# Ten FFN weight pieces loaded at once into free buffers, their sums and quantisation rescheduled, and the first loads rearranged

**Trace summary.** The page is one execution under the profiler, slowest core; times in us unless marked ns, Lnnn a source line. Parts: engine busy times, 40 slices in busy tenths (PEclk is TensorE's granted clock), DMA queues, the critical chain, the costliest instruction groups (busy, mean ns, idle before and its releaser), DMA issues.

```text
span 1172.5 us, 20101 instructions; the slowest of 8 cores (1142.9 to 1172.5 us)
## 1 busy us (share of the span) xinstructions
PE 1099.2 (94%) x5662; PEld 519.1 (44%) x5662; DVE 777.1 (66%) x1187; ACT 488.8 (42%) x1096; POOL 376.8 (32%) x424
## 2 busy tenths in 40 slices
PE   4997886999989999989999999799999999999997
PEld 2443333444434555544444444455544444444443
DVE  4555674676665558896676664677788556656954
ACT  5645330232213775634444434799930004432000
POOL 0010003343432333321111113566535454442444
PEclk9999999999999999999999999999999999999999
DMA  9599949979998876758999968765435689443442
GB/s 252 129 218 221 238 70 207 199 142 187 236 199 167 234 148 145 180 101 167 190 207 194 194 135 189 207 136 108 127 132 175 208 186 266 76 108 104 171 167 90
DMA packets 86683, 199.63 MB, mean 170 GB/s; under 512 B 9776, under 2 KB 28208, under 8 KB 83760
## 3 DMA queue, kind: packets, MB, share of 16 engines
q0 software_dynamic: 27648, 67.12, 38.1%
q1 hardware_dynamic: 58928, 131.23, 35.5%
HBM read 234.98 MB, written 30.44 MB: 226 GB/s over the span
## 4 chain that ended last, share of the span: by engine, by line
PE 70%; DMA 18%; DVE 5%; issue 4%; SPq 3%; ACT 1%; POOL 1%; DVEq 0%; ACTq 0%; POOLq 0%
PE mm L968 27%; PE mm L1027 11%; PE sc L1027 8%; DMA R<-wf 6%; PE mm L1077 5%; PE sc L1077 5%; PE av L1027 4%; PE tr L1027 3%; DMA xn<-G 3%; PE tr L1077 3%; DMA KV<-x 2%; PE av L1077 2%; DMA G<-xr 2%; DMA KV<-wf 2%; SPq L675 1%
## 5 line engine op out<-in xcount | busy, mean ns | idle before, releaser
L968 PE MATMUL mm<-R,W 128*128 128x512 bf16 x2048 | 461.4, 383 | 17.8 <-ACT R L1650 12.3
L968 PEld LDWEIGHTS mm<-R,W 128*128 128x128 f16 x2048 | 198.1, 99 | 251.6 <-issue 31.3
L1027 PE MATMUL mm<-R,W 128*128 128x512 bf16 x544 | 122.1, 379 | 2.6 <-DVE E L1312 1.6
L1733 ACT ACTIVATE G<-sc,nmax 128x128 f16<-128x128 f32 x256 | 90.6, 366 | 59.0 <-DVE nmax L1392 59.0
L1847 POOL TENSOR_TENSOR G<-G,rsum 128x512 f16<-128x512 f16 x64 | 68.0, 1062 | 140.7 <-DVE rsum L1401 140.6
L1027 PE MATMUL sc<-R,W 128*128 128x512 bf16 x408 | 94.1, 385 | 7.2 <-ACT E L1665 7.2
L1879 POOL TENSOR_TENSOR KV<-KV,G 128x512 f32<-128x512 f32 x51 | 67.0, 1313 | 97.5 <-DVE G L1504 70.2
L1027 PEld LDWEIGHTS mm<-R,W 128*128 128x128 f16 x544 | 52.8, 98 | 66.2 <-issue 3.7
L1829 POOL DMA_DIRECT2D W<-wv x54 | 29.0, 537 | 140.6 <-PE mm L1027 51.0
L1829 POOL DMA_DIRECT2D W<-wk x52 | 28.0, 539 | 143.4 <-PE mm L968 47.2
L1077 PE MATMUL mm<-R,W 128*128 128x512 bf16 x320 | 72.3, 379 | 0.0
(11 more groups left out here) (198 smaller groups left out, 1664.9 us busy)
## 6 DMA issues: line engine op xcount, KB each, us to landing
KV<-xr SPq DMA_DIRECT2D x68, 256.0 KB, 5.0
KV<-x SPq DMA_DIRECT2D x16, 1024.0 KB, 19.6
W<-wq POOLq DMA_DIRECT2D x32, 512.0 KB, 9.9
W<-wo POOLq DMA_DIRECT2D x32, 512.0 KB, 7.0
G<-wf SPq DMA_DIRECT2D x29, 512.0 KB, 7.6
W<-wfq SPq DMA_DIRECT2D x28, 512.0 KB, 3.8
W<-wv POOLq DMA_DIRECT2D x54, 256.0 KB, 8.1
W<-wk POOLq DMA_DIRECT2D x52, 256.0 KB, 7.6
```

Of the source, the lines that this page charges most:

```text
L968: m = e.matmul(mm[mm_bank(n)][:], wt, mov, start=(c == 0), stop=(c == KC - 1))
L1027: last_ = e.matmul(bank, factor(h, r, kind)[:, c * 128:(c + 1) * 128], mov, start=(c == 0 and m in (1, 2, 5)), stop=(c == 7), skip_group_c ...
L1733: m = e.activation(Abuf[b % 3][:, j * 128:(j + 1) * 128], sc[b % 2][:, j * 128:(j + 1) * 128], AF.Exp, bias=nmax[:, n % 4, j:j + 1], accum ...
```

**Old kernel.**

| | us |
|---|---|
| median of 3 runs | 1175.73 |
| the profiled execution's own time | 1174.15 |
| its span, slowest core (core 2) | 1172.5 |
| the other cores' spans | 1142.9 to 1165.8 |
| TensorE busy | 1099.2 (94%) |
| VectorE, ScalarE, GpSimd busy | 777.1, 488.8, 376.8 |

**Task.**

```python
xn = layernorm(x)                      # 16384 tokens x 2048, fp32
q, k, v = xn @ wq.T, xn @ wk.T, xn @ wv.T   # 16 heads of 128; q and k get rope
scores = einsum('bshd,bstd->bsht', q, k) / sqrt(128)   # 16 heads of one token with each other
attn = softmax(scores) @ v             # per token, then @ wo.T
w_scale = max(mean(abs(weight)), 1e-6)                 # over the whole FFN weight
w_quant = clip(round(weight / w_scale), -1, 1)
a_scale = clip(max(abs(xn), axis=-1), 1e-8)
x_quant = clip(round(xn * 127 / a_scale), -127, 127)
out = x + attn + (x_quant @ w_quant.T) * w_scale * a_scale / 127
```

**Patch.** Ten pieces instead of eight are summed in the first q projection. They get ten buffers of their own (eight in R2, and BA and BB) and are all loaded right behind x tile 7, where before a piece was loaded into one of two buffers behind each x tile from 8 on. The key stage then sums six pieces instead of eight, the value stage ten instead of twelve, and the second half's q stage six instead of four. The weight's mean is taken at slot 15 of that stage instead of 10; VectorE quantises four pieces instead of eight, and ScalarE's share begins at the first group of the second half's key stage. x tiles 0 and 1 are loaded in two halves of 1024 columns with a semaphore for the first half. The three constants (identities and mask) go from the SyncE queue to ScalarE's, under one semaphore. The loads of two residual tiles are moved behind two loads of mixed values.

```diff
--- before.py
+++ after.py
@@ -217,16 +217,16 @@
 
 
 
-NSOON, NKEYS, NEARLY = 8, 16, 28
-SUM_AT = [first(0, SQ) + 10 + 2 * p for p in range(NSOON)]
-SUM_AT += [first(0, SK) + 12 + 5 * p for p in range(NKEYS - NSOON)]
-SUM_AT += [first(0, SV) + 3 + (9 * p) // 2 for p in range(NEARLY - NKEYS)]
-SUM_AT += [first(1, SQ) + 3 + (3 * p) // 2 for p in range(32 - NEARLY)]
-WS_SLOT = 10
+NSOON, NKEYS, NEARLY = 10, 16, 26
+SUM_AT = [first(0, SQ) + 5 + 2 * p for p in range(NSOON)]
+SUM_AT += [first(0, SK) + 14 + 6 * p for p in range(NKEYS - NSOON)]
+SUM_AT += [first(0, SV) + 3 + 5 * p for p in range(NEARLY - NKEYS)]
+SUM_AT += [first(1, SQ) + 3 + 2 * p for p in range(32 - NEARLY)]
+WS_SLOT = 15
 WS_AT = first(1, SQ) + WS_SLOT
-NDVE = 8
-QUANT_AT = [first(1, SQ) + 12 + (5 * k) // 2 for k in range(8)]
-QUANT_AT += [first(1, SK) + 3 + (k - 8) * 4 for k in range(8, 32)]
+NDVE = 4
+QUANT_AT = [first(1, SQ) + 17 + 3 * k for k in range(NDVE)]
+QUANT_AT += [first(1, SK) + 1 + (k - NDVE) * 37 // 10 for k in range(NDVE, 32)]
 PIECES_AT = {}
 for _p, _n in enumerate(SUM_AT + QUANT_AT):
     PIECES_AT[_n] = _p
@@ -365,7 +365,8 @@
            for b in (BA[:, 0:512], BB[:, 0:512], S[:, 512:1024])]
     xstage = [KV[:].bitcast(TOKENS)[:, (16 + i) * 1024 + 512:(17 + i) * 1024] for i in range(4)]
     xstage += [S[:, 256:512].bitcast(TOKENS), G[:, 3072:3328].bitcast(TOKENS)]
-    wf_soon = [R[2][:].bitcast(F32)[:, 6144 + 1024 * i:7168 + 1024 * i] for i in range(2)]
+    wf_soon = [R[2][:].bitcast(F32)[:, 1024 * i:1024 * (i + 1)] for i in range(8)]
+    wf_soon += [BA[:], BB[:]]
     wf_keys = [KVx[:, 20 + 4 * i:24 + 4 * i, 1, :] for i in range(3)]
     wf_early = [G[:, 1024 * (i + 1):1024 * (i + 2)] for i in range(2)]
 
@@ -397,9 +398,8 @@
 
     xbank = [[tr[:], av[:].bitcast(BF16)], [sc[0][:].bitcast(BF16), sc[1][:].bitcast(BF16)]]
 
-    d_ident = sem("d_ident")
-    d_identh = sem("d_identh")
-    d_mask = sem("d_mask")
+    d_const = sem("d_const")
+    d_xh = [sem(f"d_xh{i}") for i in range(2)]
     d_xs = [sem(f"d_xs{i}") for i in range(6)]
     a_wq = sem("a_wq")
     d_xl = [sem(f"d_xl{i}") for i in range(3)]
@@ -425,7 +425,7 @@
     d_BB = sem("d_BB")
     d_S = sem("d_S")
     d_xt = d_x + [sem(f"d_xt{i}") for i in range(3)]
-    d_wf = [sem(f"d_wf{i}") for i in range(9)]
+    d_wf = [sem(f"d_wf{i}") for i in range(10)]
     d_q = [[sem(f"d_q{i}{j}") for j in range(2)] for i in range(5)]
     d_xr = [sem(f"d_xr{i}") for i in range(4)]
     d_out = [sem(f"d_out{i}") for i in range(4)]
@@ -496,25 +496,24 @@
 
     def wf_buf(p):
         if p < NSOON:
-            return wf_soon[p % 2]
+            return wf_soon[p]
         if p < NKEYS:
             return wf_keys[(p - NSOON) % 3]
         if p < NEARLY:
             return wf_early[p % 2]
-        return (wf_late + wf_more)[p % 4] if p < 32 else wf_late[p % 2]
+        return (wf_late + wf_more)[(p - NEARLY) % 4] if p < 32 else wf_late[p % 2]
 
     def wf_in(p):
 
         if p < NSOON:
-            return d_wf[5 + p % 2], 16 * (p // 2 + 1)
+            return d_wf[p], 16
         if p < NKEYS:
-            return d_wf[(p - NSOON) % 3], 16 * ((p - NSOON) // 3 + 1)
+            return d_wf[(p - NSOON) % 3], 16 * ((p - NSOON) // 3 + 2)
         if p < NEARLY:
-            return d_wf[3 + p % 2], 16 * ((p - NKEYS) // 2 + 1)
+            return d_wf[3 + p % 2], 16 * ((p - NKEYS) // 2 + 2)
         if p < 32:
-            k = (p - NEARLY) % 4
-            return d_wf[5 + k], 16 * ((NSOON // 2 if k < 2 else 0) + 1)
-        return d_wf[5 + p % 2], 16 * (NSOON // 2 + (p - 32) // 2 + 2)
+            return d_wf[5 + (p - NEARLY) % 4], 16 * ((p - NEARLY) // 4 + 2)
+        return d_wf[5 + p % 2], 16 * ((p - 32) // 2 + 4)
 
     def xt_at(i):
 
@@ -647,7 +646,12 @@
         def x_load(a):
             if a >= 8:
                 e.wait_ge(v_pk[0], a - 7)
-            e.dma_start(out=xsub(a), in_=x_in[a * 128:(a + 1) * 128, :]
+            at_ = 0
+            if a < 2:
+                e.dma_start(out=xsub(a)[:, 0:1024], in_=x_in[a * 128:(a + 1) * 128, 0:1024]
+                            ).then_inc(d_xh[a], 16)
+                at_ = 1024
+            e.dma_start(out=xsub(a)[:, at_:D], in_=x_in[a * 128:(a + 1) * 128, at_:D]
                         ).then_inc(d_x[a % 8], 16)
 
         def store_cols(pair):
@@ -706,8 +710,7 @@
 
         def piece_load(p):
             if p < NSOON:
-                if p >= 2:
-                    e.wait_ge(a_wa, p - 1)
+                pass
             elif p < NSOON + 3:
                 e.wait_ge(v_pk[1], 8)
             elif p < NKEYS:
@@ -726,8 +729,10 @@
                 for key in (v_k22, v_k11):
                     e.wait_ge(key, 2 * NQ)
                 e.wait_ge(p_mm, at(0, 2 * NQ - 1, 1) + 1)
+            elif p < 32:
+                e.wait_ge(a_wa, p - 3)
             elif p < 34:
-                e.wait_ge(a_wa, p - 3)
+                e.wait_ge(a_wa, p - 1)
             else:
                 e.wait_ge(*quantised(p - 34))
             to, of = wf_buf(p), piece_src(p)
@@ -800,20 +805,19 @@
                         ).then_inc(d_out[s % 4], 16)
 
         x_load(0)
-        e.dma_start(out=ident[:], in_=ident_in).then_inc(d_ident, 16)
-        e.dma_start(out=identh[:], in_=identh_in).then_inc(d_identh, 16)
-        e.dma_start(out=maskn[:], in_=mask_in).then_inc(d_mask, 16)
         for a in range(1, 8):
             x_load(a)
+        for p in range(NSOON):
+            piece_load(p)
         for a in range(8, 16):
             x_load(a)
-            piece_load(a - 8)
 
 
         for n in range(first(0, SQ) + 20, first(0, SO)):
             if n == 28:
                 store_cols(0)
                 e.wait_ge(d_cols[0], 64)
+                e.wait_ge(a_wa, NSOON)
                 load_row(BA, NEGMEAN, 1, d_BA)
                 load_row(BB, RSTD, 1, d_BB)
             if n == 30:
@@ -854,8 +858,10 @@
                     piece_load(p + 3)
                 elif NKEYS <= p < NEARLY - 2:
                     piece_load(p + 2)
-                elif NEARLY <= p < 30:
+                elif NEARLY <= p < 28:
                     piece_load(p + 4)
+                elif 30 <= p:
+                    piece_load(p + 2)
             if n in SECOND_AT:
                 second_stores(SECOND_AT[n])
             if n in FINISH_AT:
@@ -872,10 +878,12 @@
                 for key in d_q[0] + d_q[1] + d_q[2] + d_q[3]:
                     e.wait_ge(key, 16 * (8 if key in d_q[0] + d_q[1] else 4))
                 load_row(BB, QFACTOR, 0, d_BB)
-                for i in range(4):
+                for i in range(2):
                     xr_load(0, TILE_AT[0][i])
         mixed_load(1)
         mixed_load(2)
+        for i in range(2, 4):
+            xr_load(0, TILE_AT[0][i])
         for h in range(2):
             for s in range(NBATCH):
                 if h == 0 and s >= 4:
@@ -1089,7 +1097,7 @@
                     k = INDEX[h, SQ, NOB - 1, 1] - g
                     e.wait_ge(evictor(k), EVICTED[k])
             if n == 0:
-                e.wait_ge(d_mask, 16)
+                e.wait_ge(d_const, 48)
             if b < 2:
 
                 e.wait_ge((v_k11, v_k22)[b], quad_no(h, 2 * NQ - 2) + 1)
@@ -1133,10 +1141,8 @@
                              start=True, stop=True)
             m.then_inc(p_av, 1)
 
-        e.wait_ge(d_ident, 16)
-        e.wait_ge(d_identh, 16)
         e.wait_ge(g_init, 4)
-        e.wait_ge(d_mask, 16)
+        e.wait_ge(d_const, 48)
         for a in range(4):
             turn_tokens(a)
 
@@ -1176,8 +1182,11 @@
 
     def vector_prog(e):
         def moments(a):
-            e.wait_ge(d_x[a % 8], 16 * (a // 8 + 1))
             for c in range(4):
+                if a < 2 and c == 0:
+                    e.wait_ge(d_xh[a], 16)
+                elif c == (2 if a < 2 else 0):
+                    e.wait_ge(d_x[a % 8], 16 * (a // 8 + 1))
                 e.bn_stats(stats[:, a % 4, c * 6:(c + 1) * 6],
                            xsub(a)[:, c * 512:(c + 1) * 512]).then_inc(v_st, 1)
                 if c == 0 and 2 <= a < 8 and a != 4:
@@ -1228,8 +1237,6 @@
         def normalise_tile(i):
             e.wait_ge(g_xn, i + 1)
             e.wait_ge(d_BB, 16)
-            if i == 0:
-                e.wait_ge(a_wa, NSOON)
             if 12 <= i < 16:
                 e.wait_ge(d_xs[stage_at(i)], 16)
             elif i >= 18:
@@ -1251,6 +1258,7 @@
             if h == 0:
                 e.wait_ge(v_xt, 8)
                 e.wait_ge(a_xt, 8)
+                e.wait_ge(a_wa, 8)
             else:
                 e.wait_ge(d_as[which], 32)
                 for key in d_xl:
@@ -1760,6 +1768,9 @@
                 av[:].rearrange("p (g h z) -> p g h z", h=H, z=2),
                 AF.Copy).then_inc(a_av, 1)
 
+        e.dma_start(out=ident[:], in_=ident_in).then_inc(d_const, 16)
+        e.dma_start(out=identh[:], in_=identh_in).then_inc(d_const, 16)
+        e.dma_start(out=maskn[:], in_=mask_in).then_inc(d_const, 16)
```

**Effect.** The kernel now needs 1.3% less time.

The kernel after took 1160.68 us (median; 1158.72 to 1161.95), against 1175.01 us for the kernel before beside it: a ratio of 0.9868, 95% interval 0.983 to 0.9906. Ratios compare the means of the runs in the faster of the chip's two states, which is why this one is not quite that of the medians. The predicted time was 1160 us. Measured again later, beside two of the experiments, the whole change gave 0.9908 (0.9864 to 0.9952).

What follows compares the result with a forecast made beforehand. TensorE was taken to set the kernel's end, so gains come from its idle time. The sum was 1176 - 16 (first projection) - 4 (key stage) - 1 (front) + 5 (new stall) = 1160 us, range 1146 to 1172 us.

Steps and rivals of the forecast that it cites:

- The reason given for the late pieces: First projection: with two buffers each load is issued only after an earlier sum, queues behind an x tile, lands some 20 us later.
- The gain in the first projection: First projection: ten buffers, all pieces asked for at once, remove nearly all of the about 16 us lost there.
- The 4 us of clock: First projection, 90 to 150 us: granted clocks of 0.89 and 0.94 cost TensorE another 4 us or so.
- The new stall: First projection: the first wq units compete with the ten pieces and arrive later, 4 to 6 us of new stall.
- The term for the key stage's wait: Head of the key stage: first sum two products later, six pieces instead of eight, gain 3 to 5 of 7.2 us.
- The new slots in the later stages only shift work that TensorE does not wait for: Later stages: the moved slots touch only work TensorE does not wait for; no term in the sum.
- The front: Start of the kernel: halved x tiles and moved constants give at most 1 us, as x loads are limited by bytes.
- The way to a slower kernel: First wq units 20 us behind the pieces, x tiles 8 to 15 shift, late sums delay the attention's softmax: 1182 us.

**Why the time was right and its terms were not.**

The prediction named the right place, TensorE's idle time in the first projection and at the head of the key stage. It forecast 1160 us, and 1160.68 us were measured. Its sum was 16 us gained in the first projection, 5 us lost there to a new stall, 4 us gained at the head of the key stage and 1 us at the front. That the total met the measurement so closely is luck: the parts came out otherwise, one term that it left at nothing made up for others that fell short, and the same change measured 0.9868 of the kernel before once and 0.9908 (0.9864 to 0.9952) another time.

**Main cause.** The chip's DMA engines were full from 60 to 150 us (share 1.01, 1.02 and 0.91) and half empty from 30 to 60 us (0.54). ScalarE's sums of weight pieces stood in its program in front of the evictions that TensorE needs, so that every late piece held TensorE up. The change puts these bytes into the half-empty stretch: on the slowest core ScalarE's wait for them fell from 28.8 us to nothing, TensorE's wait for evictions from 12.3 us to nothing, and the key stage began at 158.5 instead of 165.1 us. The second share comes from the key and value stages, which also carry fewer pieces now: on that core they shortened from 207.9 to 200.2 us, on the mean of the cores from 199.9 to 195.2 us. That bytes hold these stages is shown by a kernel that loads a quarter of each piece there, with all else as with eight early pieces at once: it measured 0.9805 (0.9742 to 0.9867), where whole pieces gave 0.9955 (0.9918 to 0.9993). How much of this second share the fewer pieces of the change bring is less certain, as told below.

**The reason given for the late pieces was half wrong.** The prediction said that each load is issued only after an earlier sum and then queues behind an x tile. With that dependence removed, eight buffers but every load still behind its x tile, the kernel took 1.0013 (0.9973 to 1.0053) of the time before. The third to the eighth piece were asked for 8 to 12 us earlier, but took 25.2 us to land instead of 17.2 us (medians, the same core in both), and ScalarE waited 29.2 us as ever. Only with the loads at once did the wait go, and the key stage began 12.4 us earlier than there (153.7 against 166.1 us on the mean of the cores). Removing the dependence alone was worth nothing; when the bytes travel was worth the gain. The Trainium skill, DMA: Bandwidth & Descriptors, section "Issuing engines are not separate DMA queues", has it that DMAs of the scalar, sync and gpsimd engines end up on the same 16 DMA engines and interleave there. The traces agree: with SyncE's pieces on their way between 60 and 150 us, wq units from GpSimd's queue took 15.8 us to land (median), and one asked for at 31.64 us, before any piece, took 9.30 us.

**The gain in the first projection was there, but not all of it lasted.** A net 11 us were forecast for it (16 less the stall of 5). The key stage began 6.6 us earlier than in the kernel before, on core 2 and on the mean of the cores, and in the pair on another chip, loads at once against loads in their old places, 12.4 us. The 12.3 us of waiting did vanish. The 4 us of clock came back only in part: in the profiled execution TensorE was busy 30 of 30 us from 90 to 150 us, but at granted clocks of 0.94 and 0.97 it did 133 and 137 matmuls where 141 fit at full clock. With eight pieces at once the clock was 1.00 there, so this differs between executions, and why stays open. In the whole time eight pieces at once by themselves measured 0.9955 (0.9918 to 0.9993), and the whole early part of the change (ten pieces at once, six summed in the key stage, all later slots as before) 0.995 (0.9916 to 0.9984): some 6 us, where the forecast adds up to 11 us for the first and to 15 us, with the key stage's 4 us, for the second. Much of what was missing is a wait at the head of the key stage, told below.

**The new stall was sized right, its clock left out.** 4 to 6 us were forecast for the first wq units. TensorE waited 5.8 us for them, against 0.4 us before, and lost 2.3 us more because the group behind the wait ran at the lower clock (5.89 instead of 3.61 us). It could not be had back by order: with the pieces held until the fifth unit had landed, TensorE's wait for units fell to 1.7 us, but on the slowest core an x tile then took 33.45 us behind the pieces, TensorE waited 15.7 us, and the kernel measured 0.9934 (0.9898 to 0.997).

**The term for the key stage's wait failed.** The prediction took 3 to 5 us off the 7.2 us wait of TensorE for the copy into E, as the first sum comes two products later. It stayed 7.2 us on core 2. It was also a figure of one core: on the mean of the cores the wait was 1.0 us before and 3.3 us after, so it grew. Between the old slot (12) and the new (14) ScalarE evicts nothing, so the sum stood in front of the same copy, that of slot 15. With the key-stage sums moved on to slot 16 that wait was gone, but on the slowest core ScalarE then held up the next eviction by 6.6 us, and the kernel measured 0.9882 (0.9816 to 0.9948), like the kernel after. The wait hangs on the piece's landing, not on the slot, and it grows when the key stage begins earlier and the piece does not follow. Two kernels with eighteen whole pieces each in the key and value stages, on one chip, give the figures; they differ in the slots of the sums as well. With the early part of the change alone (ten pieces at once, six summed in the key stage) the key stage began 10.6 us earlier than with the later part alone (early pieces as before, ten pieces in the value stage, new later slots), but ScalarE's first sum there only 4.7 us earlier; TensorE waited 8.3 us for the copy against 0.1 us, and the two stages took 211.8 against 197.6 us (means of the cores). What did go on core 2 were two waits of TensorE that the sum had left out, 3.2 us for a sum of weights and 1.3 us for a bank, which make about the same 4 us.

**"The new slots in the later stages only shift work that TensorE does not wait for" was right behind the first scores and probably wrong ahead of them.** From the first attention scores to the end nothing was gained: 795.0 us before and 797.5 us after on the mean of the cores. The value stage is another matter. The later part alone (ten pieces in the value stage instead of twelve, and the new slots of the later sums, the mean and the quantisation, with the early pieces as before) measured 0.996 (0.9918 to 1.0002), which does not exclude nothing; on top of the early part it took the time from 0.995 (0.9916 to 0.9984) to 0.9861 (0.9807 to 0.9915), and 8.0 of the 9.1 us between their two profiled executions lie in the key and value stages (211.8 to 203.8 us), from which it takes 1 MB of pieces. The whole change, measured beside it at 0.9908 (0.9864 to 0.9952), overlaps the early part, so the size is open; 0.995 and 0.996 together make 0.991. Whether the bytes or the wider spacing of the sums do it was not told apart, and the number of pieces is not all, as the two kernels with eighteen show. As far as these figures go, this term, left at nothing, is what made up for the early part's missing microseconds.

**The front gave nothing, where 1 us was in the sum.** The first matmul of the projection came at 30.60 us, against 29.60 us before; without the halves and the moved constants the kernel measured 0.9861 (0.9807 to 0.9915), not above the 0.9908 of the whole change beside it. The way to a slower kernel that the prediction named, first weight units 20 us late and x tiles late behind the pieces, did not come about, though x tiles that come late behind the pieces are what the held-back loads above ran into.

**What to carry to other kernels.**

When an engine waits for a load in front of work that others need, look at the DMA share of the stretch in which the load travels before adding buffers: eight buffers with the loads in a full stretch gained nothing, the same buffers filled in a half-empty stretch did. Before moving a waiting instruction in an in-order stream, list what stands between its old and its new slot; if nothing does, the wait stays, and if the data are late, it only changes its name. And follow the time won through the stages behind: here loads at once brought the key stage forward by 12.4 us on one chip and 11.4 us of it lasted, while on another chip the early part alone waited 8.3 us there for a piece that came hardly earlier. Ask what the next stage waits for, whether that is asked for earlier too, and read the wait on every core before putting the slowest core's into a sum.

**What was not expected of the hardware.**

A DMA issue can itself take several us. In the chain of the kernel after, most of SyncE's issues of the residual tiles (256 KB each) take 1.2 to 2.3 us and one of them 7.88 us, where the first loads of the program took 0.39 to 0.42 us (start us, us, what):

```profile
1.07 0.39 SPq L651
...
161.19 1.44 SPq L679
162.67 7.88 SPq L679
```

The first key-stage piece stands behind these issues in SyncE's program; it was asked for at 178.01 us, 26.6 us after the first of them. The DMA share was 1.03 from 160 to 178 us and 0.61 in the first 7.6 us. That a long issue waits for room in the queue would fit these figures, and was not tested.
